# A graph network's third layer: its loop goes by pairs of slots, dense units cover 14 source blocks

## The edit

The loop goes by pairs of slots. A pair's edge matmuls use four banks; its eight one-hot matmuls accumulate one sum, so VectorE adds two masked products per pair instead of four. Pair sums and dense units share banks 4 and 5, at different columns. A dense unit covers 14 source blocks (28 matmuls, one reduction), is put beside a pair in two halves, and starts with the ninth cycle. Attributes come with one DMA per pair. The node stages are run at the slots named in NODE_AT. The tail has 56 units and four strip buffers, two of which can be loaded before the last edges are added.

```diff
-LAG = CYCLE // 2
-NODE_STAGES = 11
-NODE_FROM = 2
-SRC_G = 7
-SPAN = 7
-UNITS = BLOCKS // SPAN
-DENSE_FROM = 6
+NODE_AT = (6, 7, 9, 9, 11, 11, 13, 13, 13, 15, 15)
+LAG = NODE_AT[0]
+SRC_G = 14
+SPAN = SRC_G // 2
+UNITS = HALF_B // SPAN
+DENSE_FROM = SPAN + 1
 LOOPED = (CYCLES - DENSE_FROM) // SPAN
+MORE = CYCLES - DENSE_FROM - LOOPED * SPAN
-STRIPS = 7
-TAIL_UNITS = BLOCKS - UNITS
+TAIL_FIRST = LOOPED * HALF_B + (MORE + 1) * UNITS
+TAIL_LEFT = HALF_B - (MORE + 1) * UNITS
+TAIL_UNITS = TAIL_LEFT + HALF_B
+STRIPS = 4
...
-                sp.wait_ge(S("l2_added"), 2 * EVEN)
                 def last_strip(t, k):
                     w, group, v = tail_unit(t)
                     if not isinstance(t, int) or t >= STRIPS:
                         sp.wait_ge(S("l3_unit"), w + (3 - STRIPS))
-                    elif t >= STRIPS - 2:
-                        sp.wait_ge(S("l3_unit"), LOOPED * BLOCKS + UNITS + (t - STRIPS) + 3)
-                    load_strip(strips[k], 1, group, v).then_inc(S(f"l3_last{k}"), 16)
+                    elif t < 2:
+                        sp.wait_ge(S("l3_unit"), w + 2 - 2 * t)
+                    else:
+                        sp.wait_ge(S("l2_added"), 2 * PAIRS)
+                    load_strip(strips[k], group, v, 1).then_inc(S(f"l3_last{k}"), 16)
...
+                def join_pair(q, c, j):
+                    if not isinstance(q, int) or q >= 2:
+                        dve.wait_ge(S("l2_sum"), q - 1)
+                    for k in range(2):
+                        n, s = q * 2 + k, (j + k) % SLOTS
+                        dve.wait_ge(S(f"l2_rows{s}"), c * (16 * CYCLE) + (j // SLOTS + 1) * (16 * SLOT))
+                        dve.wait_ge(S("l2_pre"), n + 1)
+                        vec.tensor_tensor(L2E["act"][:, s, :, :].rearrange("p k f -> p (k f)"), ps[:, s, :],
+                                          rows[:, s, :, :].rearrange("p k f -> p (k f)"), ALU.add).then_inc(S("l2_joined"), 1)
+                    for k in range(2):
+                        s = (j + k) % SLOTS
+                        ins = one_hot(L2E["oh"][:, s, :, :], rel_st, c * (CYCLE // SLOTS) + j // SLOTS, s)
+                    ins.then_inc(S("l2_oh"), 1)
...
+                def pre_pair(q, c, j):
+                    pe.wait_ge(S(f"l2_ea{j // 2 % 2}"), c * (8 * CYCLE_P) + (j // 4 + 1) * 16)
+                    if not isinstance(q, int) or q >= 2:
+                        pe.wait_ge(S("l2_joined"), q * 2 - 2)
+                    for s in range(j % SLOTS, j % SLOTS + 2):
+                        for k in range(SLOT):
+                            ins = mm(ps[:, s, k * HID:(k + 1) * HID], L2E["ea"][:, s, k, :], w_e[:, :], start=True, stop=True)
+                        ins.then_inc(S("l2_pre"), 1)
+
+                def sum_pair(p, j, b):
+                    pe.wait_ge(S("l2_relu"), p * 2 + 2)
+                    pe.wait_ge(S("l2_oh"), p + 1)
+                    if not isinstance(p, int) or p >= 2:
+                        pe.wait_ge(S("l2_added"), p * 2 - 2)
+                    for s in range(j % SLOTS, j % SLOTS + 2):
+                        for k in range(SLOT):
+                            ins = mm(ps[:, 4 + b, 6 * D:6 * D + HID], L2E["oh"][:, s, k, :], L2E["act"][:, s, k, :],
+                                     start=s == j % SLOTS and k == 0, stop=s != j % SLOTS and k == SLOT - 1)
                     ins.then_inc(S("l2_sum"), 1)
...
                 def slot(c, j):
+                    q = c * CYCLE_P + j // 2
+                    if j % 2 == 0:
+                        if not isinstance(q, int) or q >= 1:
+                            sum_pair(q - 1, (j - 2) % CYCLE, j // 2 % 2)
+                    elif not isinstance(q, int) or q + 1 < PAIRS:
+                        pre_pair(q + 1, c + (j + 1) // CYCLE, (j + 1) % CYCLE)
...
+                def unit_half(o, b, strip, group):
+                    for h in range(SRC_G):
+                        ins = mm(ps[:, 4 + b, o * 3 * D:(o + 1) * 3 * D], strip[:, o, h, :],
+                                 NODE["pieces"][:, bass.ds(group * SRC_G + h, 1), :].rearrange("p o w -> p (o w)"),
+                                 start=h == 0, stop=h == SRC_G - 1)
+                    return ins
```

More of the change, by code:

```diff
@@ L299, in gnn_kernel @@
         node_w = lambda at, words: big[:, (BLOCKS + 1) * HID + at:(BLOCKS + 1) * HID + at + words]
-        strip_words = 2 * SRC_G * PART // 2
-        NODE = dict(strip=node_w(0, 2 * strip_words).bitcast(BF16).rearrange("p (b o h j) -> p b o h j", b=2, o=2, j=PART),
+        strip_words = SRC_G * PART // 2
+        NODE = dict(strip=node_w(0, 2 * strip_words).bitcast(BF16).rearrange("p (o h j) -> p o h j", o=2, j=PART),
                     m=node_w(2 * strip_words, 2 * HID).rearrange("p (b f) -> p b f", b=2),
@@ L327, in gnn_kernel @@
         L2N["sums"] = l3_sums
-        strips = [tail_strips[:, k, :, :, :] for k in range(STRIPS - 2)] + [NODE["strip"][:, k, :, :, :] for k in range(2)]
+        strips = [NODE["strip"], maps[:, 0:2 * SRC_G * PART].bitcast(BF16).rearrange("p (o h j) -> p o h j", o=2, j=PART)
+                  ] + [tail_strips[:, k, :, :, :] for k in range(STRIPS - 2)]
         edges = RING["adj"][:, 0, :, :].rearrange("p h j -> p (h j)").bitcast(I32).rearrange("p (k t) -> p k t", k=2)
-        masks = tile_row[:, 0:4 * EVEN_COLS // SLOT].bitcast(F32).rearrange("p (k n) -> p k n", k=2)
+        masks_at = 2 * SRC_G * PART
+        masks = maps[:, masks_at:masks_at + 4 * PAIR_COLS].bitcast(F32).rearrange("p (k n) -> p k n", k=2)
+        pair_block = maps[0:1, masks_at + 4 * PAIR_COLS:masks_at + 5 * PAIR_COLS]
         L3 = dict(sums=rows[:, 0, 0, :].rearrange("p (b f) -> p b f", b=2))
@@ L342, in gnn_kernel, with nodes_at, cycles, step @@
         DENSE = {"l1a": 0, "l1b": 1, "l3": 2}
[L344 to L350, removed]
+        def nodes_at(node, p, j):
+            for stage, at in enumerate(NODE_AT):
+                if at == j:
+                    node(p, stage)
+        def cycles(eng, slot, node, unit, spans=((0, LOOPED),), after=lambda c, j: None):
+            def step(c, j, dense=None):
+                slot(c, j)
+                if dense:
+                    unit(dense[0], dense[1], j, dense[2])
+                after(c, j)
+                nodes_at(node, c - 1, j)
@@ L352, in cycles @@
             for j in range(CYCLE):
[L353 to L356, removed]
+                step(1, j)
+            with eng.Fori(2, DENSE_FROM) as c:
                 for j in range(CYCLE):
-                    slot(c, j)
-                    node_at(node, c, j)
+                    step(c, j)
             for first, last in spans:
                 with eng.Fori(first, last) as g:
-                    with eng.Fori(0, SPAN // 2) as i:
+                    with eng.Fori(0, SPAN) as i:
@@ L363, in cycles @@
                         for j in range(CYCLE):
[L364 to L375, removed]
@@ L376, in cycles @@
-            for j in range(CYCLE):
[L377 to L386, removed]
-        def tail_unit(t):
[L390 to L399, removed]
+                            step(g * SPAN + i + DENSE_FROM, j, (g, i, first))
+            with eng.Fori(0, MORE) as i:
+                for j in range(CYCLE):
+                    step(i + (LOOPED * SPAN + DENSE_FROM), j, (LOOPED, i, LOOPED))
+            for j in range(CYCLE):
+                step(CYCLES, j, (LOOPED, MORE, LOOPED))
@@ L401, in finish, with unit_of, tail_nodes @@
+        def unit_of(g, i, u):
+            return g * HALF_B + i * UNITS + u, i * UNITS + u
+        def tail_unit(t):
+            if isinstance(t, int) and t < TAIL_LEFT:
+                return t + TAIL_FIRST, LOOPED, t + (HALF_B - TAIL_LEFT)
+            return t + TAIL_FIRST, LOOPED + 1, t - TAIL_LEFT
+        def tail_nodes(node, t):
+            for j in range(2 * t, 2 * t + 2):
+                nodes_at(node, HALF_B - 1, j + NODE_AT[0])
         def finish(sp):
@@ L576, in _ @@
[L576 to L580, removed]
-                def slot(c, j):
[L583 to L591, removed]
@@ L593, in load_strip, with pair_attributes @@
-                def load_strip(strip, half, group, v):
+                def pair_attributes(q, b, i):
+                    if not isinstance(q, int) or q >= 2:
+                        sp.wait_ge(S("l2_pre"), q * 2 - 2)
+                    count = PAIR_T if not isinstance(q, int) else min(PAIR_T, TILES - q * PAIR_T)
+                    sp.dma_start(L2E["ea"][:, 2 * b:2 * b + 2, :, :].rearrange("f s t e -> f (s t) e")[:, 0:count, :],
+                                 A["edge_attr_T"][bass.ds(q * PAIR_T, count), :, :].rearrange("t f e -> f t e")
+                                 ).then_inc(S(f"l2_ea{b}"), 16)
@@ L594, in load_strip @@
+                for q in range(CYCLE_P):
+                    pair_attributes(q, q % 2, q // 2)
+                def slot(c, j):
+                    if j % 2 == 0 and (not isinstance(c, int) or c * CYCLE_P + j // 2 < PAIRS):
```

(171 more changed lines are left out.)

43 lines of the change are left out of this document (18 added, 25 removed).

## The computation

```python
# third layer: h is the normalized node state, row/col are sources/destinations of edges
h = jnp.concatenate([x[row], edge_attr], axis=1)
h = jax.nn.relu(h @ W1 + b1)
h = h @ W2 + b2
agg = scatter_mean(h, col, x.shape[0])
g = jnp.concatenate([x, agg], axis=1)
g = jax.nn.relu(g @ W3 + b3)
x = x + (g @ W4 + b4)
# fourth layer
h = jnp.maximum(_layernorm(x, axis=-1), 0.0)
x = x + segment_sum(h[src], dst, num_segments=n_nodes)
```

## Where the time went without the edit

| | before |
|---|---|
| time, median of 3 runs | 10491.56 us (10491.25 to 10493.17) |
| profiled execution, its own time | 10487.03 us |
| its span | 10485.2 us |
| TensorE busy | 8553.3 us (82%) |
| VectorE busy | 6421.4 us (61%) |
| GpSimd busy | 6325.4 us (60%) |
| ScalarE busy | 2703.7 us (26%) |
| bytes by DMA | 1942.42 MB, mean 185 GB/s |

### One profiled run, no edit

The page is one execution under the profiler, slowest core; times in us unless marked ns, Lnnn a source line. Parts: engine busy times, 40 slices in busy tenths (PEclk is TensorE's granted clock), DMA queues, the critical chain, the costliest instruction groups (busy, mean ns, idle before and its releaser), DMA issues.

```text
span 10485.2 us, 226353 instructions
## 1 busy us (share of the span) xinstructions
PE 8553.3 (82%) x64328; PEld 7230.0 (69%) x64329; DVE 6421.4 (61%) x13586; ACT 2703.7 (26%) x6347; POOL 6325.4 (60%) x6642
## 2 busy tenths in 40 slices
PE   4777777777777777739998998888888888888888
PEld 3555555555555555539998997777777777777777
DVE  7788888888888888851112223455555555555556
ACT  1444444444444444400000000111111111111110
POOL 3777777777777777730000003777777777777773
PEclk6778787877777777769999997578787878778788
DMA  3455555555555555459998995245555555555557
GB/s 80 149 162 170 168 162 174 164 166 172 163 170 168 163 169 169 157 183 355 355 355 311 378 378 197 66 119 148 147 146 145 147 147 145 146 147 149 145 146 231
DMA packets 916783, 1942.42 MB, mean 185 GB/s; under 512 B 204850, under 2 KB 604736, under 8 KB 865858
## 3 DMA queue, kind: packets, MB, share of 16 engines
q1 hardware_dynamic: 676304, 1603.67, 44.0%
q0 software_dynamic: 213488, 325.21, 13.6%
q10 hardware_dynamic: 26626, 9.63, 0.3%
HBM read 1493.06 MB, written 444.79 MB: 185 GB/s over the span
## 4 chain that ended last, share of the span: by engine, by line
POOL 48%; issue 24%; PE 18%; DVE 4%; DMA 3%; POOLq 1%; DVEq 0%; ACT 0%; ACTq 0%; SPq 0%
POOL rows L664 28%; POOL rows L710 19%; PE ps L1970 16%; DMA rows<-r_table,idx 3%; PE ps L2069 1%; POOL near_got L660 1%; DVE act L1471 1%; POOL xh L686 1%; DVE big L1133 0%; PE ps L1942 0%; PE ps L1955 0%; PE ps L1935 0%; POOLq L657 0%; PE ps L2047 0%; DMA xh<-x 0%
## 5 line engine op out<-in xcount | busy, mean ns | idle before, releaser
L710 POOL DMA_INDIRECT rows<-r_table,idx x3128 | 2976.6, 952 | 2776.9 <-ACT idx L736 1858.5
L664 POOL DMA_INDIRECT rows<-q_table,idx x3232 | 3054.8, 945 | 985.0 <-issue 985.0
L1970 PE MATMUL ps<-big,ring 128*128 128x195 bf16 (+1 forms) x19208 | 1708.0, 248 | 186.7 <-DVE big L1380 186.7
L1970 PEld LDWEIGHTS ps<-big,ring 128*128 128x128 bf16 x19208 | 1663.2, 98 | 207.6 <-DVE big L1380 129.2
L784 ACT CAST xh<-ps 128x784 f32 (+1 forms) x1616 | 1338.3, 828 | 1374.0 <-PE ps L1885 1338.6
L2047 PE MATMUL ps<-act,oh 128*128 128x128 f32 x6256 | 1208.0, 353 | 586.2 <-DVE big L1557 558.7
L2047 PEld LDWEIGHTS ps<-act,oh 128*128 128x128 f32 x6256 | 1021.2, 248 | 733.0 <-DVE big L1557 656.7
L1471 DVE TENSOR_TENSOR act<-ps,rows 128x512 f32<-128x512 f32 x782 | 540.4, 691 | 1519.4 <-DMA rows<-r_table,idx 1350.2
L1245 DVE TENSOR_TENSOR oh_hot<-ps,codes 128x1568 bf16<-128x1568 f32 x809 | 1425.8, 1762 | 0.0
L865 ACT ACTIVATE act<-act 128x512 f32<-128x512 f32 x782 | 492.3, 630 | 3327.9 <-DVE act L1471 3317.0
L1843 PE MATMUL ps<-big,ohT 128*128 x9708 | 1291.5, 215 | 5.2 <-DVE ohT L1221 5.1
(11 more groups left out here) (305 smaller groups left out, 7586.3 us busy)
## 6 DMA issues: line engine op xcount, KB each, us to landing
ring<-adjacency SPq DMA_DIRECT2D x196, 1792.0 KB, 8.3
big<-adjacency SPq DMA_DIRECT2D x626, 448.0 KB, 7.7
ring<-adjacency SPq DMA_DIRECT2D x196, 1344.0 KB, 8.1
adjacency<-xh SPq DMA_DIRECT2D x202, 896.0 KB
adjacency<-xh SPq DMA_DIRECT2D x202, 672.0 KB
rel_row<-step_rel SPq DMA_DIRECT2D x405, 256.0 KB
scan_table<-big SPq DMA_DIRECT2D x404, 256.0 KB
rows<-q_table,idx POOLq DMA_INDIRECT x3232
```

The lines of the kernel that those rows point to most:

```text
L664: nc.gpsimd.indirect_dma_start(out=rows0[:, s, k, :], out_offset=None, in_=q_table, in_offset=bass.IndirectOffsetOnAxis(idx[:, s, k:k + 1] ...
L710: nc.gpsimd.indirect_dma_start(out=rows[:, s, k, :], out_offset=None, in_=r_table, in_offset=bass.IndirectOffsetOnAxis(idx[:, s, k:k + 1], ...
L1970: ins = mm(ps[:, k // 2, 0:3 * width], RING["adj"][:, k // 2, source, :], t[:, source, :, :].rearrange("p k f -> p (k f)"), start=source = ...
```

## Timing with the edit

Run time stayed within half a per cent, up by 0.17%.

The changed kernel took 10509.56 us (median of 40 runs, 10506.34 to 10513.4) against 10491.66 us before: a ratio of 1.0017, 95% interval 1.0012 to 1.0022. It is slower by about 18 us. In the profiled executions the span grew by 22.0 us, from 10485.2 to 10507.2 us; there the kernel before happened to be 4.6 us quicker than its median (10487.03 us of its own time), the changed one was at its median (10509.39 us).

A forecast was written before the change was run, and what follows sets the result against it. GpSimd was taken to bound the loop, TensorE or transfers the larger tail: from about 10360 us the end comes 16 to 28 us later, less the loop's 3, about 21 us, so 10512 us, range 10497 to 10530.

The forecast's parts named there:

- That the loop gains some 3 us at best, since not one gather is saved: Third layer's edge loop: bound by GpSimd's gathers, one per 1.25 us; less VectorE work gains some 3 us at best.
- That two strips loaded ahead save 5 us: Start of the tail behind the edge loop: loading two strips ahead saves some 5 us.
- That the transfers need 143 us at 382 GB/s: Tail of dense units: 51.4 MB of strips plus 3.2 MB of output at 382 GB/s take 143 us.
- That VectorE's three dependent operations per unit set the pace of the second half of the tail before: Tail before the change, later part: 208 matmuls in 20 us looks like VectorE's three dependent operations, which bigger units halve.
- The strongest way to the other side: Loop and tail: GpSimd freed of about 21 us, transfers at TensorE's pace, end near 10488 us; no chance of its own.

## Looking back

### Why the prediction was right, and where its steps were off

The prediction said slower by about 20 us (10512 us); the kernel is slower by 18 (10509.56 us).

The main cause: the change leaves more dense work behind the loop. The dense units (the matmuls of the fourth layer's sum that are put beside the third layer's edges) start two cycles later and go by 14 source blocks, so 1,568 matmuls and 51.4 MB of strips (the adjacency blocks that they load) are left for the tail instead of 1,176 and 38.5 MB. In the loop this work was free, since GpSimd's gathers set the loop's length: in the kernel before they came at the same pace with dense units beside them (399 in 500 us, with 2,906 matmuls) and in a window without any (161 in 200 us, with 664 matmuls; the row below, whose last busy time and count are GpSimd's). In the tail it shows: the last reduction comes 151.2 us behind the last gather instead of 129.3. With the changed kernel's tail cut to the matmuls and bytes of before, and all else as changed, the ratio to the kernel before fell from 1.0017 (1.0012 to 1.0022) to 0.9991 (0.9982 to 1.0000).

```profile
6500.00:6700.00 200.00, 169.08 (x664) 147.75 (x664) 90.42 (x312) 30.73 (x88) 151.24 (x161) 0.50 0.26 66
```

**That the loop gains some 3 us at best, since not one gather is saved: right in kind, a little low.** VectorE's busy time fell from 295 to 234 us in a window of 500 and TensorE's from 419 to 379, but GpSimd issued 399 gathers in both, 1.25 us each. From first to last the gathers took 3931.4 us before and 3927.0 after, 4.4 us less; over all profiles of either loop the gain is 3.0 to 8.4 us (3929.9 and 3931.4 us against 3923.0 to 3927.0). The gathers themselves were busy for 6.3 us less (2970.3 instead of 2976.6), nearly all of it in the layer's first 26 (26.3 us instead of 32.4); which part of the change did that, no run took apart.

**That two strips loaded ahead save 5 us: right.** The first strip is issued 9.1 us earlier (10352.84 against 10361.91 us), and the tail's first matmul starts 4.3 us earlier, although the last sum of edges ends 2 us later; a wait of 6.3 us for the first strip is gone.

**That the transfers need 143 us at 382 GB/s: the mechanism was right, the rate too low.** After the change the strips come at 401 to 406 GB/s, a unit (0.917 MB of strips and 0.066 MB of output) takes 2.42 us, and the tail takes 138.9 us from first matmul to last reduction. At 405 GB/s its 54.6 MB would take 135 us, less than the 143 forecast. But the transfers did not run at that rate from the start: the third strip waits for the last edges to be added (9.9 us of the DMA queue's time), and the core moved 194 GB/s from 10350 to 10360 us and 264 to 10375. From the first load to the last reduction 147.3 us passed. That the transfers bind and not TensorE was shown by taking each away. With a quarter of the tail's matmuls left out the pace stayed at 2.42 us a unit, 406 GB/s, with TensorE waiting for strips, and the time at a ratio of 1.0015 (1.0005 to 1.0025). With half of each strip not loaded TensorE did a unit in 2.29 us and the ratio was 1.0008 (0.9999 to 1.0018). Part of the better rate comes from the longer rows or from having half as many transfers: with the same strips loaded in rows of 1,792 bytes instead of 3,584, and so in twice as many transfers, the pace was 2.505 us at 390 to 392 GB/s.

The Trainium skill, in "DMA: Bandwidth & Descriptors", section "Why small descriptors are slow (HBM only)", gives each packet a fixed cost of about 3 cycles beside one for each 32 bytes. By that, as an estimate, 1,792 bytes would take 59 cycles and 3,584 bytes 115, a rate 2.6% higher for the longer rows; the runs here show 406 against 392 GB/s, 3.6%, the same way, with the number of transfers changed too.

**That VectorE's three dependent operations per unit set the pace of the second half of the tail before: wrong.** The prediction read it off from 208 matmuls in 20 us and VectorE's dependent operations. With one of the three taken out of the kernel before, VectorE was busy 12.47 us of 20 instead of 15.57, and 209 matmuls and 383 GB/s stayed, with the time at a ratio of 1.0001. What did bind is not shown by a run of its own. The 381 to 384 GB/s, at the largest DMA share of the windows shown (1.09), point to the transfers there too, where each unit of half the size writes an output block of the same size; that is argued and not shown.

This error did not reach the forecast, because its sum was taken from bytes over rate. The prediction does not say how its terms make 21 us: from the tail's first load before the change, at 10361.9 us, less 5 for the strips loaded ahead and plus 143 for the transfers, the last reduction would come 21.7 us later than before, less the loop's 3 us some 19. Measured, 21.9 us were added behind the last gather and 4.4 us gained in the loop. That the first of these comes so near is in part luck: the rate was taken too low, and the slow start of the transfers was left out, and the two errors cancel.

**The strongest way to the other side,** GpSimd freed of the 21 us that its long gathers and stalls cost and the tail at TensorE's pace, came only in small part: 4.4 of the 21 us were gained. The 10488 us given for this case are not worked out from its two terms, which together would end earlier. The transfers, at 2.42 us a unit, held the tail; TensorE alone, at 2.29 us, would have been 7.5 us quicker there (56 x 0.13).

### What to carry to other kernels

Where one engine's fixed rate sets a loop, other work laid beside it is free as long as it keeps within that rate, and the number to watch in a change of the loop is how much of that work is left for the end. Count the units on either side of the seam, in bytes as well as in instructions, before the saving on an engine that has slack. A tail that two resources share almost evenly (2.29 and 2.42 us a unit here) gives next to nothing when only one of them is relieved: a quarter fewer matmuls gained about 3 us, half the bytes of the strips about 8.5 (neither is clear of the intervals, but the pace in the traces agrees), and both together 39.5.

### What the runs showed of the hardware

A window can show TensorE full and still not be TensorE's. In the changed kernel's tail it is busy 20.00 us of 20 with 234 matmuls; with half the transfers it is again busy 20.00 us, with 245 or 246. What gives it away is the weight loads: 18.70 us busy in the first case and 20.00 in the second.

The Trainium skill says so, in "Perfetto Trace Analysis", section "Identifying the Most-Contended Engine": a matmul busy share is no good measure of how near TensorE is to its limit, and the busy share of the weight loads is one to use instead. The two windows agree.

One core moved 401 to 406 GB/s through the middle of the tail (10400 to 10480 us) with strips in rows of 3,584 bytes, and 390 to 392 with the same strips in rows of 1,792 and twice as many transfers; output blocks in rows of 256 bytes were written beside them in both. The period of GpSimd's gathers, 1.25 us, did not change although VectorE's load beside it fell by a fifth.
